# Cross-attention twice, in blocks of 512 rows: scores by two row tiles of 64 rows, keys and values renewed per batch by DMA, and small work moved between units

**Trace summary.** One profiled execution on the slowest core, in us unless ns is written; L12 is line 12 of the kernel. 1 busy time (PEld: TensorE's weight loads), 2 busy tenths in 40 slices (PEclk: granted clock), 3 DMA queues, 4 the chain that ended last, 5 costly groups with the idle time before them and its releaser, 6 DMA issues.

```text
span 1216.4 us, 26715 instructions
## 1 busy us (share of the span) xinstructions
PE 1080.3 (89%) x8720; PEld 852.8 (70%) x8720; DVE 896.7 (74%) x1860; ACT 728.5 (60%) x1119; POOL 731.5 (60%) x977
## 2 busy tenths in 40 slices
PE   5876889999989998999989998999999999999876
PEld 4765667777767776777767876777777777777654
DVE  5854777786768777787867777787768868777865
ACT  3444666565666665566656656666655656666552
POOL 3214355666758575766747666675746667675855
PEclk9977999999999999999999999999999999999998
DMA  7547375666756575676646566475566656565533
GB/s 271 159 127 145 95 155 113 152 138 128 161 93 150 117 151 125 128 161 110 165 81 162 121 147 138 105 172 108 139 110 153 137 128 161 103 147 112 126 81 91
DMA packets 389155, 163.19 MB, mean 134 GB/s; under 512 B 354413, under 2 KB 354925, under 8 KB 389025
## 3 DMA queue, kind: packets, MB, share of 16 engines
q1 hardware_dynamic: 389025, 161.49, 59.3%
HBM read 39.42 MB, written 21.32 MB: 50 GB/s over the span
## 4 chain that ended last, share of the span: by engine, by line
PE 57%; issue 11%; ACT 11%; DVE 8%; POOL 6%; DMA 3%; SPq 2%; ACTq 1%; POOLq 0%; DVEq 0%
PE misc L644 23%; PE misc L755 11%; PE scores L775 11%; PE heads_out L791 8%; PE misc L741 4%; ACT k_now L920 3%; DVE prob L1144 2%; POOL zc L556 2%; ACT prob L931 2%; ACT xT L897 2%; DMA probT<-part 2%; ACT part L930 1%; ACT zc L904 1%; POOL part L567 1%; POOL rstd L503 1%
## 5 line engine op out<-in xcount | busy, mean ns | idle before, releaser
L567 POOL TENSOR_TENSOR part<-prob,part 128x616 f16<-128x616 f32 x256 | 348.3, 1363 | 377.1 <-ACT prob L931 371.6
L644 PE MATMUL misc<-xT,w_q 128*128 128x512 f32 x1536 | 406.2, 411 | 3.9 <-DVE xT L1116 3.9
L644 PEld LDWEIGHTS misc<-xT,w_q 128*128 128x128 f32 x1536 | 286.0, 193 | 64.3 <-DVE xT L1116 4.7
L930 ACT ACTIVATE part<-prob 128x616 f16<-128x616 f32 x256 | 182.7, 714 | 201.7 <-DVE prob L1144 141.5
L775 PE MATMUL scores<-k_now,q_all 128*128 128x308 f16 x1536 | 258.6, 307 | 14.9 <-DVE prob L1144 14.9
L791 PEld LDWEIGHTS heads_out<-v_now,probT 128*128 128x128 f16 x3840 | 163.1, 100 | 149.0 <-issue 63.3
L791 PE MATMUL heads_out<-v_now,probT 128*128 128x66 f16 (+1 forms) x3840 | 193.0, 204 | 83.9 <-DVE zc L1162 36.4
L1144 DVE TENSOR_TENSOR prob<-scores,top 128x616 f32<-128x616 f32 x256 | 203.5, 795 | 14.6 <-POOL part L567 6.8
L1136 DVE TENSOR_REDUCE top<-scores 128x8 f32<-128x616 f32 x256 | 199.7, 780 | 15.0 <-issue 13.4
L755 PE MATMUL misc<-w_o,cT 128*128 128x512 f32 x768 | 210.6, 415 | 0.1
L895 ACT ACTIVATE q_all<-misc,cols 128x512 f16<-128x512 f32 x128 | 87.9, 687 | 170.2 <-PE misc L644 169.8
(11 more groups left out here) (90 smaller groups left out, 1013.2 us busy)
## 6 DMA issues: line engine op xcount, KB each, us to landing
xnew<-x SPq DMA_DIRECT2D x64, 256.0 KB, 2.9
xin<-xnew SPq DMA_DIRECT2D x64, 256.0 KB, 2.5
result<-zc SPq DMA_DIRECT2D x64, 256.0 KB, 2.5
v_now<-value_images SPq DMA_DIRECT2D x32, 396.0 KB, 3.7
probT<-part SPq DMA_TRANSPOSE x512, 2.6
value_images<-v_now SPq DMA_DIRECT2D x2, 1584.0 KB, 7.9
x<-w_turned SPq DMA_DIRECT2D x3, 1024.0 KB, 6.6
x<-wk SPq DMA_DIRECT2D x1, 1024.0 KB, 9.2
```

Of the source, the lines that this page charges most:

```text
L567: pool.tensor_tensor(parts[LO][u % 2][:, 0:UK], prob[u % 2], parts[HI][u % 2][:, 0:UK], ALU.subtract).then_inc(s_plow, 1)
L644: mm = pe.matmul(dst, w[a][:, k, g * P:(g + 1) * P], act[b][:, k, :], start=(n == 0), stop=(n == 3 * KC - 1))
L930: act.activation(parts[HI][u % 2][:, 0:UK], p, ACT.Exp).then_inc(s_phigh, 1)
```

**Old kernel.**

| | before |
|---|---|
| median of three runs | 1218.48 us |
| profiled execution, its own time | 1218.26 us |
| span of the profiled execution | 1216.4 us |
| TensorE matmuls, busy | 1080.3 us (89%) |
| TensorE weight loads, busy | 852.8 us (70%) |
| VectorE, busy | 896.7 us (74%) |
| ScalarE, busy | 728.5 us (60%) |
| GpSimd, busy | 731.5 us (60%) |
| key copies on ScalarE | 128 copies, 91.9 us |
| granted TensorE clock, mean | 0.951 of full speed |

**Task.**

```python
# layer 0
xn = layernorm(x, gamma_x, beta_x);  fn = layernorm(ctx, gamma_f, beta_f)
q, k, v = heads(xn @ Wq), heads(fn @ Wk), heads(fn @ Wv)
x1 = x + softmax(q @ k.T / sqrt(32)) @ v
# layer 1
Q = heads(x1 @ Wq1.T + bq);  K = heads(ctx @ Wk1.T + bk);  V = heads(ctx @ Wv1.T + bv)
z = softmax(Q @ K.T / sqrt(32)) @ V @ W_o.T + b_o + x1
out = (z - mean(z)) / sqrt(var(z) + eps) * ln_gamma + ln_beta
```

**Modification.** The scores are made with 64 contracted rows at a time: for each of the three products the upper and the lower half of the rows have a matmul of their own, with the 154 columns of the two heads whose keys lie in these rows. The halves write different banks, so that the scores lie in the order (row half, head group, head) and no longer (head group, head); the exponential and the low part put them back in the old order as they write. Keys and values are renewed once per batch, both by DMA. On GpSimd, ScalarE and VectorE several steps of the two normalisations move to other units. On VectorE the reciprocal of the denominators stands ahead of the second taking of a projection, and the division of the heads ahead of the statistics.

```diff
+        def by_rows(a):
+            return a.rearrange("p (r g c) -> p r g c", r=2, g=2)
+        def by_heads(a):
+            return a.rearrange("p (g r c) -> p r g c", r=2, g=2)
...
+            def renew_keys(layer, b):                       # sync
+                if not exists(b) or b % PER_BATCH:
+                    return
...
+                    sp.wait_ge(s_scores, unit(layer, b - 1, UNITS - 1))
+                for part in range(GH):
+                    r = slice(part * HD, (part + 1) * HD)
+                    sp.dma_start(k_now[layer][r, :, :, part * C:(part + 1) * C], k_all[layer][r, b // PER_BATCH])\
+                      .then_inc(s_k[layer], 16)
             def renew_values(layer, b):
-                if not exists(b):
+                if not exists(b) or b % PER_BATCH:
                     return
...
-                pool.tensor_tensor(parts[LO][u % 2][:, 0:UK], prob[u % 2], parts[HI][u % 2][:, 0:UK],
-                                   ALU.subtract).then_inc(s_plow, 1)
+                pool.tensor_tensor(by_heads(parts[LO][u % 2][:, 0:UK]), by_rows(prob[u % 2]),
+                                   by_heads(parts[HI][u % 2][:, 0:UK]), ALU.subtract).then_inc(s_plow, 1)
...
                         if at == (0, 1):                    # gpsimd
-                            finish(m - 2, 0)
                             if steady:
                                 x_columns(m + 1, 2)
+                        elif at == (0, 2):
+                            finish(m - 2, 0)
...
                             add_x(m, 1, odd)
+                        elif at == (0, 6):
                             finish(m - 2, 1)
                         elif at == (0, 7):
+                            if not late:
+                                last_columns(m - 2, 2)
                             add_x(m, 2, odd)
                         elif at == (1, 0) and not late:
-                            last_columns(m - 2, 2)
+                            finish(m - 2, 2)
...
                 for g in range(2):                          # tensor
-                    for r, (i, j) in enumerate(((HI, HI), (HI, LO), (LO, HI))):
-                        mm = pe.matmul(scores[:, half, g, 0:GK], q[i][:, 2 * half + g, t * P:(t + 1) * P],
-                                       k_now[layer][:, j, 2 * half + g, :], start=(r == 0), stop=(r == 2))
+                    for n, (i, j) in enumerate(((HI, HI), (HI, LO), (LO, HI))):
+                        for r in range(2):
+                            rows, cs = slice(r * 64, (r + 1) * 64), slice(r * 2 * C, (r + 1) * 2 * C)
+                            mm = pe.matmul(scores[:, half, r, g * 2 * C:(g + 1) * 2 * C],
+                                           q[i][rows, 2 * half + g, t * P:(t + 1) * P],
+                                           k_now[layer][rows, j, 2 * half + g, cs], start=(n == 0), stop=(n == 2),
+                                           skip_group_check=True)
...
-            def renew_keys(layer, b, part):                 # scalar
...
-                act.activation(k_now[layer][r, :, :, part * C:(part + 1) * C], src[r], ACT.Copy)\
-                   .then_inc(s_k[layer], 1)
...
-                act.activation(parts[HI][u % 2][:, 0:UK], p, ACT.Exp).then_inc(s_phigh, 1)
+                act.activation(by_heads(parts[HI][u % 2][:, 0:UK]), by_rows(p), ACT.Exp).then_inc(s_phigh, 1)
...
+                        if done:                            # vector
+                            invert(*done)
                         take_low(item_at(*step_before(m, layer, u), 1), odd)
                         if done:
-                            invert(*done)
+                            norm_heads(odd, *done)
                         stats = stats_at(m, layer, u)
                         if stats:
                             first_part, second_part, b, t = stats
                             first_part(b, t)
-                        if done:
-                            norm_heads(odd, *done)
-                        if stats:
                             second_part(b, t)
```

More of the change, by code:

```diff
@@ L414, in store @@
                 sp.dma_start(dst, zc[:, t, :]).then_inc(s_stored[t], 16)
+            def renew_keys(layer, b):
+                if not exists(b) or b % PER_BATCH:
+                    return
+                if b == 0:
+                    sp.wait_ge(s_clear, 7)
+                    sp.wait_ge(s_klow, 2 * KC)
+                else:
+                    sp.wait_ge(s_scores, unit(layer, b - 1, UNITS - 1))
[3 more added lines that the diff above has]
+                      .then_inc(s_k[layer], 16)
             def renew_values(layer, b):
-                if not exists(b):
+                if not exists(b) or b % PER_BATCH:
                     return
-                n = b // PER_BATCH
-                if isinstance(b, int) and b == 0:
+                if b == 0:
                     sp.wait_ge(s_place, 16 * len(places) * 2)
@@ L424, in renew_values @@
                     sp.wait_ge(s_pv, unit(layer, b - 1, UNITS - 1))
-                src = v_images[layer]
-                sp.dma_start(v_now[layer][:], src[:, n]).then_inc(s_v[layer], 16)
+                sp.dma_start(v_now[layer][:], v_images[layer][:, b // PER_BATCH]).then_inc(s_v[layer], 16)
             def turn(layer, b, u):
@@ L448, in round_ @@
                         if at == (0, 2):
+                            renew_keys(1, m - 1)
+                        elif at == (0, 3):
                             store(m - 2, 0)
-                        elif at == (0, 3):
                             renew_values(1, m - 1)
@@ L457, in round_ @@
                             keep(m + 1, 1)
-                            store(m - 2, 1)
                         elif at == (0, 7):
                             load(m + 2, 1)
+                            store(m - 2, 1)
                         elif at == (1, 0):
                             keep(m + 1, 2)
+                            if m >= 0:
+                                renew_keys(0, m + 1)
                         elif at == (1, 1):
                             load(m + 2, 2)
+                            if not late:
+                                store(m - 2, 2)
                         elif at == (1, 2):
@@ L468, in round_ @@
                             load(m + 2, 3)
-                            renew_values(0, m + 1)
-                            if not late:
+                            if m >= 0:
+                                renew_values(0, m + 1)
+                        elif at == (1, 4):
+                            if late:
                                 store(m - 2, 2)
-                        elif at == (1, 4):
-                            store(m - 2, 2 if late else 3)
                             if m == -1:
@@ L477, in round_ @@
                             store(m - 2, 3)
+                        elif at == (1, 6) and not late:
+                            store(m - 2, 3)
+            renew_keys(0, 0)
+            renew_values(0, 0)
             for m in range(FIRST, BLOCKS + 1):
@@ L609, in round_ @@
                             add_x(m, 3, odd)
-                        elif at == (1, 2):
+                        elif at == (1, 2) and late:
+                            last_columns(m - 2, 3)
+                        elif at == (1, 3):
                             if late:
-                                last_columns(m - 2, 3)
-                            else:
                                 finish(m - 2, 2)
-                            if not is_int(m, -1):
+                            elif not is_int(m, -1):
                                 x_columns(m + 2, 0)
-                        elif at == (1, 3):
-                            finish(m - 2, 2 if late else 3)
-                            if not is_int(m, -1):
+                        elif at == (1, 4):
+                            if late:
+                                finish(m - 2, 3)
+                            elif not is_int(m, -1):
                                 x_columns(m + 2, 1)
-                        elif at == (1, 4) and late:
+                        elif at == (1, 5) and not late:
                             finish(m - 2, 3)
@@ L766, in make_scores @@
                     if u == 0:
-                        pe.wait_ge(s_k[layer], b * GH + GH)
+                        pe.wait_ge(s_k[layer], (b // PER_BATCH) * (16 * GH) + 16 * GH)
                 if not is_int(n, 2):
@@ L783, in weigh_values @@
                 if u == 0:
-                    pe.wait_ge(s_v[layer], b * 16 + 16)
+                    pe.wait_ge(s_v[layer], (b // PER_BATCH) * 16 + 16)
                 half, y = u % 2, heads_out
@@ L905, in apply_last @@
                                scale=rstd2[:, t:t + 1]).then_inc(s_applied, 1)
-            def renew_keys(layer, b, part):
[L909 to L919, removed]
-                act.activation(k_now[layer][r, :, :, part * C:(part + 1) * C], src[r], ACT.Copy)\
```

(11 more changed lines are left out.)

**Outcome.** Faster: a run takes 5.3% less time than it did.

The changed kernel took 1154.12 us (median of four runs, 1152.05 to 1156.88) against 1218.16 us for the kernel before; the ratio is 0.9472, with a 95% interval of 0.9445 to 0.95. That is 64 us less.

A forecast was written before the change was run, and what follows sets the result against it. The prediction took TensorE to bound the kernel in the steady rounds; from 1218 us it took 74 for the scores and 20 for the stalls, and gave back 20: 1144 us, range 1105 to 1192.

The forecast's parts named there:

- give-back of 20 us: Whole kernel: 20 us added back, as faster scores leave less cover for softmax, transposes and division; reordered probabilities may cost a little.
- The scores' term: TensorE's score matmuls in two row halves, partly side by side: 0.79 to 0.50 us in each of 256 units, 74 us less.
- The term for the stalls: TensorE's waits: key copies leave ScalarE, heads are normalised ahead of the statistics, GpSimd work is spread; 20 us less together.
- The rival forecast: Score halves don't overlap; twelve matmuls take 0.95 us, not 0.79, adding 41 us against 20 won: 1239 us; slower had 0.06.

**Why the prediction was right in its total and wrong in its terms.**

The measured 1154.1 us lies within the range of 1105 to 1192 us, 10 us above the 1144 forecast. That the total holds is luck: two errors cancel. After its give-back of 20 us the prediction left 54 us to the scores, and 8 to 10 came; it gave 20 us to the rest of the change, and 55 came.

**The main cause of the gain.** The prediction gave the scores in row tiles the large part (74 us of 94) and the rest of the change 20. The runs showed the reverse. With the scores left in six matmuls of full height and all else changed the kernel took 1162.5 us against 1217.3 for the kernel before, timed beside it: 54.7 us of the 64. With the row tiles alone it took 1219.6 us, which is no gain; on top of the rest they bring 8 to 10 us (1162.5 to 1154.1 by the medians; ratios to the kernel before of 0.9554 and 0.9472). What made the kernel faster are the keys and values renewed once per batch by DMA (alone 1179.1 us, 39 us less) and the steps moved between units on GpSimd, ScalarE and VectorE (alone 1183.2 us, 34 us less; of this VectorE's order, with the division of the heads ahead of the statistics, alone 12). Together they give 55 and not 73, so in part they gain the same time.

**The scores' term: the step that failed.** The prediction let the scores of a unit (128 rows and 8 heads) fall from 0.79 us to 0.50, won 0.29 us in each of 256 units, and allowed a few hundredths for the change between array shapes. For the scores themselves it was right: the chain of waits shows 0.51. For the unit it was not. A whole unit with a projection in which TensorE waits for nothing went from 4.13 to 4.05 us, 0.08 rather than 0.29. From the start of the scores to the start of the projection it had been 0.69 us, not 0.79, since the projection's first matmul starts, by its record, before the last of the scores has ended; that step fell by 0.19, and 0.10 of it was lost in a gap ahead of the scores. With the same twelve matmuls over all 128 rows this gap was gone (0.56 us instead of 0.66, start of the weighted values to start of the scores), which ties it to the change of shape; that unit took 4.23 us. About 0.11 us more lie behind the scores in the changed kernel, by an estimate: 0.50 us against half of the 0.78 that the twelve took at full height. So for undisturbed units the term is 0.08 x 256 = 20 us, not 74. Over the whole kernel, with TensorE's time at half clock counted half, the row tiles took 32 us of its work alone (1028.4 to 996.2) and 34 on top of the rest (1029.6 to 995.8), still less than half of 74.

**Of this work little reached the end.** The prediction expected faster scores to leave less cover and gave back 20 us. The direction was right and the size depended on what else was there. With the row tiles alone 11 of the 32 us went to a lower clock (0.938 on the mean, where it was 0.951), so that TensorE was busy for 21.5 us less, and it was unoccupied for 21.9 us more: the chain ran over GpSimd's passes of about 1.28 us each and a transposing DMA of 5.77 us, which the scores don't shorten, and TensorE's share of the chain fell from 57% to 45%. With the rest of the change in place TensorE's busy time fell by 37.8 us and 27.8 of them came back as idle time.

**The term for the stalls was undersized, 20 for 55 us.** It was read from the right rows: two key copies of 0.7 us on the chain and 46.5 us of waits for the division in 800 us. Two things were missed. First, the links lie in series in the trace of the kernel before: the division behind statistics, a taking of a transposed tile behind a key copy, a normalised tile behind GpSimd's passes of about 1.28 us, so that each waits for all ahead of it. With all but the scores changed TensorE was idle for 33.0 us less (136.1 to 103.1). Second, a stall can cost twice. After a wait of 2.08 us for the division in the kernel before, the next weighted values took 1.18 instead of 0.57 us and the scores 1.54 instead of 0.79, at a granted clock of 0.50, which is the lower of the two levels (1.2 GHz). The mean granted clock of the profiled executions was 0.951 before, 0.965 with all but the scores changed and 0.976 with the renewals alone; TensorE was busy at half clock for 103.8, 61.2 and 34.0 us of them, and the same 8720 matmuls took 1080.3, 1060.2 and 1049.4 us. The prediction had no term for this.

**The rival forecast** (halves that don't overlap, 1239 us) did not happen: twelve matmuls of full height need 0.78 us from start to next start, in 64-row halves 0.50.

**What stays open.** The renewals were not taken apart into the key copies gone from ScalarE (91.9 us of busy time) and the value DMAs that are now 8 for 32. That key copies lay on the chain is shown; that the value DMAs had no part is not: no wait of TensorE in the kernel before ends with one, but the 93 transposes that were under way beside one took 2.9 us to land and the other 419 took 2.6 (medians). Nor were the moves of GpSimd's, ScalarE's and the stores' steps run without VectorE's order; their share, about 22 us, is a difference of two runs. Why the clock comes out as it does is open too: it doesn't follow the idle time, as the kernel with all but the scores changed was idle for less (103.1 us) than the one with the renewals alone (128.3) and had the lower clock (0.965 against 0.976).

**What to carry to other kernels.**

Before crediting a faster matmul, take the sum over a whole undisturbed unit from start to start, not the one group that shrank, and then ask whether the stretches in which TensorE waits would end any sooner: here 32 us less of work brought nothing as long as GpSimd, ScalarE and a transpose set their end. Small operations of other engines that stand in a waiting stretch can weigh more than their own length, for TensorE can come out of the stretch at a lower clock, as it did here after a wait of 2.08 us. Array shapes that alternate in every unit should be charged about 0.1 us on each side, by what this kernel shows; a block of 0.69 us gained 0.08 by the split of its rows.

**What the runs showed of the hardware that was not expected.**

- Alternating between matmuls of 128 rows and of 64 rows cost 0.10 us on the way in (0.56 to 0.66) and about 0.11 on the way out (0.50 against half of 0.78), with nothing waited for.
- Twelve f16 matmuls of 154 columns took 0.09 us longer than six of 308 columns with the same total of columns (0.78 and 0.69, start of the scores to start of the projection), though no shape changed; ahead of a transposition it was 0.03 us (0.82 and 0.79).
- The same 8720 matmuls had 1049.4 to 1080.3 us of busy time, at mean granted clocks of 0.976 and 0.951; with the time at half clock counted half it was 1028 to 1032 us in all of these kernels.
- The row tiles came with a lower clock: 0.936 to 0.942 in the executions with them alone, against 0.948 to 0.961 for the kernel before timed beside them; 0.963 to 0.967 in those of the changed kernel, against 0.965 to 0.978 with the scores left at full height.
